# Modulation inside the chunk stage, and a wide top-2 search in the slots

### What does this kernel compute?

```python
mod = (_silu(L0_c) @ L0_wmod).reshape(L0_c.shape[0], 6, 1, -1)
sa, ca, ga, sb, cb, gb = (mod[:, 0], mod[:, 1], mod[:, 2], mod[:, 3], mod[:, 4], mod[:, 5])
ga = (2 * (ga >= 0) - 1) * jnp.maximum(jnp.abs(ga), 0.25)
...
h = _layernorm(x, axis=-1) * (1 + ca) + sa
x = x + ga * _L0_attn_ref(h, ...)
...
logits = jnp.einsum('btd,ed->bte', x, gate_w) + expert_bias
topk_logits, topk_idx = jax.lax.top_k(logits, TOP_K)
topk_w = jax.nn.softmax(topk_logits, axis=-1)
onehot = jax.nn.one_hot(topk_idx, E_TOT, dtype=x.dtype)
w = jnp.einsum('btk,btke->bte', topk_w, onehot)
```

### What does the change do?

The modulation stage is gone. The chunk stage loads the modulation weights into two buffers that it does not use until later, computes the shift and scale columns of the first layer by eight narrow products directly in transposed form, and computes the rows of both layers between the first tiles; the rows are stored from within the stage. TensorE waits for the identity and the projection weights, each with its own semaphore. In the slots, eight-wide maximum and index instructions per tile are replaced by operations over all 64 tiles at once: maximum, its lowest place, and the same again with the first place taken out. The exponential stands ahead of the weight loads in ScalarE's queue, and the numbers table is loaded first.

```diff
-def build_modulation(nc, d):
...
+        c_raw = sb("mod_c", [P, 2, HALVES * BATCH])
+        c_silu = sb("mod_c_silu", [P, 2, HALVES * BATCH])
+        mod_rows = [sb(f"mod_rows{l}", [BATCH, MODS]) for l in range(2)]
+        mod_tmp = sb("mod_tmp", [BATCH, 2, 2, DIM])
+        mod_weights = [whole[:, 0:HALVES * MODS].rearrange("p (k f) -> p k f", k=HALVES) for whole in (kk, qkd)]
...
-        CONSTS = 16 * (5 + 4 * BATCH)
+        CONSTS = 16 * 3
+        proj_in = sem("proj_in")
+        ident_in, c_in_sem, silued, columns_done, columns_ready = map(sem, ("ident_in", "mod_c_in", "mod_silued", "mod_columns_done", "mod_columns_ready"))
+        mod_multiplied, mod_copied, mod_order, gated, mod_stored = map(sem, ("mod_multiplied", "mod_copied", "mod_order", "mod_gated", "mod_stored"))
+        first_weights_in = sem("mod_first_weights_in")
+        mod_weights_in = [sem(f"mod_weights_in{l}") for l in range(2)]
+        SCALES = 2 * DIM
+
+        def load_mod(queue, l, k, columns, signal):
+            queue.dma_start(mod_weights[l][:, k, columns], d["wmod"][l].rearrange("(k p) n -> p k n", p=P)[:, k, columns]).then_inc(signal, 16)
...
+                def store_mod(l):
+                    sync.wait_ge(gated, at(l + 1))
+                    for b in range(BATCH):
+                        store_rows(d["mod"][l, b * GROUPS_PER_BATCH:(b + 1) * GROUPS_PER_BATCH, :].unsqueeze(0), l, b, GROUPS_PER_BATCH)
+                        if l == 1:
+                            store_rows(d["mod_steps"][b * steps_per_batch:(b + 1) * steps_per_batch, :].unsqueeze(0), l, b, steps_per_batch)
+
+                for l in range(2):
+                    sync.dma_start(c_raw[:, l, :], d["cT"][l]).then_inc(c_in_sem, 16)
                 load_x(0)
-                sync.dma_start(weights[:, :, :], d["w_proj"].rearrange("(k p) n -> p k n", p=P)).then_inc(consts, 16)
-                sync.dma_start(ident[:, :], d["ident"]).then_inc(consts, 16)
+                sync.dma_start(ident[:, :], d["ident"]).then_inc(ident_in, 16)
+                sync.dma_start(weights[:, :, :], d["w_proj"].rearrange("(k p) n -> p k n", p=P)).then_inc(proj_in, 16)
                 sync.dma_start(dt_bias[:, :], d["dt_bias"].partition_broadcast(P)).then_inc(consts, 16)
                 sync.dma_start(rate[:, 0, :], d["A_log"].partition_broadcast(P)).then_inc(consts, 16)
                 sync.dma_start(parity[:, :], d["parity"]).then_inc(consts, 16)
-                for b in range(BATCH):
-                    for n, m in enumerate((MOD_SA, MOD_CA)):
-                        for k in range(HALVES):
-                            column = d["mod"][0, b * GROUPS_PER_BATCH, m * DIM + k * P:m * DIM + (k + 1) * P]
-                            sync.dma_start(mod_T[:, b, n, k:k + 1], column.rearrange("(p a) -> p a", a=1)).then_inc(consts, 16)
                 load_x(1)
...
+                    if n in (5, 6):
+                        store_mod(n - 5)
...
-                pe.wait_ge(consts, at(CONSTS))
+                def mod_columns():
+                    pe.wait_ge(first_weights_in, at(32))
+                    pe.wait_ge(silued, at(1))
+                    for n, m in enumerate((MOD_SA, MOD_CA)):
+                        for half in range(HALVES):
+                            for k in range(HALVES):
+                                mm = pe.matmul(t2_ps[:, (n * HALVES + half) * BATCH:(n * HALVES + half + 1) * BATCH], mod_weights[0][:, k, m * DIM + half * P:m * DIM + (half + 1) * P],
+                                               c_silu[:, 0, k * BATCH:(k + 1) * BATCH], start=(k == 0), stop=(k == HALVES - 1), skip_group_check=True)
+                    mm.then_inc(columns_done, 1)
+
+                def mod_rows_of(l):
+                    if l == 0:
+                        pe.wait_ge(mod_weights_in[0], at(32))
+                    else:
+                        pe.wait_ge(mod_weights_in[1], at(32))
+                        pe.wait_ge(mod_copied, at(1))
+                    for n in range(MODS // 512):
+                        for k in range(HALVES):
+                            mm = pe.matmul(pair_ps[0:BATCH, n, :], c_silu[:, l, k * BATCH:(k + 1) * BATCH], mod_weights[l][:, k, n * 512:(n + 1) * 512],
+                                           start=(k == 0), stop=(k == HALVES - 1))
+                    mm.then_inc(mod_multiplied, 1)
...
+                mod_columns()
+                pe.wait_ge(ident_in, at(16))
                 turn(0, 0)
+                pe.wait_ge(proj_in, at(16))
                 single(1, turning_rows=False, pairing=False, solving=False)
+                mod_rows_of(0)
+                pe.wait_ge(columns_ready, at(2))
                 single(2, pairing=False, solving=False)
+                mod_rows_of(1)
+                pe.wait_ge(mod_copied, at(2))
                 single(3, solving=False)
...
-                act.wait_ge(consts, at(CONSTS))
-                act.activation(rate[:, 1, :], rate[:, 0, :], ACT.Exp).then_inc(rate_ready, 1)
+                for k in range(HALVES):
+                    load_mod(act, 0, k, slice(0, SCALES), first_weights_in)
+                act.wait_ge(c_in_sem, at(32))
+                act.activation(c_silu[:, :, :], c_raw[:, :, :], ACT.Silu).then_inc(silued, 1)
+                for k in range(HALVES):
+                    load_mod(act, 0, k, slice(SCALES, MODS), mod_weights_in[0])
+                for k in range(HALVES):
+                    load_mod(act, 1, k, slice(0, MODS), mod_weights_in[1])
+
+                def copy_mod(l):
+                    act.wait_ge(mod_multiplied, at(l + 1))
+                    act.copy(mod_rows[l][:, :].rearrange("b (n f) -> b n f", n=MODS // 512), pair_ps[0:BATCH, 0:MODS // 512, :]).then_inc(mod_copied, 1)
...
                 root(0)
+                act.wait_ge(columns_ready, at(2))
                 copy_turned(0)
                 for n in range(ITERATIONS):
+                    if n in (1, 2):
+                        copy_mod(n - 1)
                     if n + 1 < TILES:
                         copy_turned(n + 1)
+                    if n == 2:
+                        act.wait_ge(consts, at(CONSTS))
+                        act.activation(rate[:, 1, :], rate[:, 0, :], ACT.Exp).then_inc(rate_ready, 1)
...
+                def take_columns():
+                    vec.wait_ge(columns_done, at(1))
+                    turned_mod = t2_ps[:, 0:2 * HALVES * BATCH].rearrange("p (n k b) -> p n b k", n=2, b=BATCH)
+                    vec.tensor_copy(mod_T[:, :, 0, :], turned_mod[:, 0]).then_inc(columns_ready, 1)
+                    vec.tensor_scalar(mod_T[:, :, 1, :], turned_mod[:, 1], 1.0, None, ALU.add).then_inc(columns_ready, 1)
...
                 normalize_tile(0)
+                take_columns()
                 normalize_tile(1)
+                vec.memset(decay[:, :], 0.0).then_inc(cleared, 1)
+                vec.wait_ge(cleared, at(1))
+                vec.memset(view(decay[:, :], [DIM + 1, T], [T, HEADS]), 1.0).then_inc(cleared, 1)
+                vec.wait_ge(cleared, at(2))
+                vec.wait_ge(consts, at(CONSTS))
                 for n in range(ITERATIONS):
+                    if n in (3, 4):
+                        gate_mod(n - 3)
+                    if n == 4:
+                        vec.wait_ge(rate_ready, at(1))
...
-        best = sb("best", [P, TILES, 8])
-        best_at = sb("best_at", [P, TILES, 8], INT)
-        best_n = sb("best_n", [P, TILES, 8])
+        best = sb("best", [P, PICKS, TILES])
+        lowest = sb("lowest", [P, TILES])
...
+        at_best, without_first = weighted[:, 0, :, :], weighted[:, 1, :, :]
...
+                sync.dma_start(numbers[:, :], d["numbers"]).then_inc(numbers_in, 16)
...
+                act.wait_ge(gap_ready, at(1))
+                act.activation(gap[:, 1, :], gap[:, 0, :], ACT.Exp).then_inc(gap_exp, 1)
                 for e in range(E):
                     act.dma_start(weights[:, e, 0:W1].rearrange("p (k f) -> p k f", k=HALVES), d["ffn1_w1T"][e].rearrange("(k p) f -> p k f", p=P)).then_inc(weights_in, 16)
                     act.dma_start(weights[:, e, W1:].rearrange("p (c f) -> p c f", c=FC), d["ffn1_w2T"][e].rearrange("(c p) f -> p c f", p=P)).then_inc(weights_in, 16)
-                act.wait_ge(gap_ready, at(1))
-                act.activation(gap[:, 1, :], gap[:, 0, :], ACT.Exp).then_inc(gap_exp, 1)
...
-                for n in range(TILES):
-                    vec.max(best[:, n, :], logits[:, n, :]).then_inc(found, 1)
-                vec.wait_ge(found, at(TILES))
-                for n in range(TILES):
-                    vec.max_index(best_at[:, n, :], best[:, n, :], logits[:, n, :]).then_inc(found, 1)
-                vec.wait_ge(found, at(2 * TILES))
                 seq = Chain(vec, order)
-                vec.wait_ge(consts, at(96))
-                seq.tell(vec.tensor_tensor(gap[:, 0, :], best[:, :, 1], best[:, :, 0], ALU.subtract), gap_ready, 1)
```

(71 more changed lines are left out.)

### Where does the old version spend its time?

The page is one execution under the profiler, slowest core; times in us unless marked ns, Lnnn a source line. Parts: engine busy times, 40 slices in busy tenths (PEclk is TensorE's granted clock), DMA queues, the critical chain, the costliest instruction groups (busy, mean ns, idle before and its releaser), DMA issues. The chain is left out here.

```text
span 3310.5 us, 107730 instructions
## 1 busy us (share of the span) xinstructions
PE 2453.9 (74%) x42096; PEld 1819.2 (55%) x42096; DVE 2013.1 (61%) x5544; ACT 1330.2 (40%) x3183; POOL 980.1 (30%) x1247
## 2 busy tenths in 40 slices
PE   4988897347888884674677488888887169999990
PEld 2555555345555553553344355555555159999980
DVE  2377888945666663454821477777776665555547
ACT  2666675335666663442500144344443002222223
POOL 0222232113555552111000222222211016666650
PEclk7999998555555555877777699999997589999995
DMA  3357797774444435655289322222221612222218
GB/s 100 139 188 263 260 322 256 281 279 100 103 96 107 102 90 157 200 183 189 115 350 370 99 75 93 83 86 92 92 89 66 219 27 89 85 86 84 51 34 308
DMA packets 350551, 497.37 MB, mean 150 GB/s; under 512 B 119901, under 2 KB 269680, under 8 KB 345673
## 3 DMA queue, kind: packets, MB, share of 16 engines
q1 hardware_dynamic: 260040, 274.57, 25.7%
q0 software_dynamic: 67584, 177.02, 16.4%
q10 hardware_dynamic: 22784, 44.11, 3.6%
HBM read 311.69 MB, written 190.46 MB: 152 GB/s over the span
## 5 line engine op out<-in xcount | busy, mean ns | idle before, releaser
L1106 ACT ACTIVATE ss_write_ps<-ss_state,ss_gammas 128x64 f32<-128x64 f32 x1024 | 263.2, 302 | 196.6 <-DVE ss_state L1154 196.6
L2866 PE MATMUL se_up_ps<-se_xT,se_w 128*128 128x128 f32 x2176 | 266.5, 276 | 0.0
L477 PE MATMUL dc_rows_ps<-dc_weights,dc_hT 128*128 128x512 f32 x512 | 259.0, 630 | 7.6 <-ACT dc_rows L606 6.3
L2874 PE MATMUL se_y_ps<-se_w,se_aT 128*128 128x256 f32 x1088 | 257.2, 379 | 0.0
L2931 DVE COPY se_w<-mx_weights 128x2048 f32 x136 | 168.0, 1237 | 144.2 <-issue 132.7
L2866 PEld LDWEIGHTS se_up_ps<-se_xT,se_w 128*128 128x128 f32 x2176 | 255.1, 193 | 0.2 <-DVE se_w L2931 0.2
L2829 POOL DMA_INDIRECT scratch_picked<-se_y,se_give x136 | 200.5, 1475 | 67.7 <-issue 51.9
L2823 POOL DMA_INDIRECT se_xs<-scratch_h,se_take x136 | 141.6, 1041 | 256.5 <-DVE se_take L2948 240.8
L1154 DVE TENSOR_TENSOR ss_state<-ss_write_ps,ss_block_mask 128x128 f32<-128x128 f32 x512 | 129.9, 291 | 135.0 <-PE ss_write_ps L1071 135.0
L1028 POOL DMA_DIRECT2D scratch_solved_u<-ss_solved x256 | 135.8, 530 | 247.4 <-DVE ss_solved L1149 225.7
L1071 PE MATMUL ss_write_ps<-ss_solved,ss_k_rows 16*64 16x64 f32 x4096 | 180.9, 322 | 37.5 <-DVE ss_solved L1149 36.7
(11 more groups left out here) (393 smaller groups left out, 5548.0 us busy)
## 6 DMA issues: line engine op xcount, KB each, us to landing
scratch_rows<-dc_rows POOLq DMA_DIRECT2D x64, 512.0 KB, 6.5
scratch_vw<-dc_out POOLq DMA_DIRECT2D x64, 512.0 KB, 6.0
ex_w<-in_w_all SPq DMA_DIRECT2D x32, 1024.0 KB, 19.9
dc_c_rows<-scratch_rows SPq DMA_DIRECT2D x64, 384.0 KB, 5.7
w_first<-in_w_all SPq DMA_DIRECT2D x24, 1024.0 KB, 19.6
ss_wq_rows<-scratch_vw SPq DMA_DIRECT2D x128, 128.0 KB
scratch_picked<-wa_zeros ACTq DMA_DIRECT2D x32, 512.0 KB, 3.2
cb_y<-scratch_picked SPq DMA_DIRECT2D x32, 512.0 KB, 9.1
```

What stands on the lines that cost most here:

```text
L477: mm = pe.matmul(to, hT[i][:, k, :], weights[:, k, columns], start=(k == 0), stop=(k == HALVES - 1), skip_group_check=True)
L1106: ins = act.activation(write_ps[b][:, k, 0:WIDTH], state[b][:, k, :], ACT.Copy, scale=gammas[i][:, b, k, c:c + 1])
L2866: mm = pe.matmul(up_ps[i % 2][:, c * P:(c + 1) * P], w[i % (2 * AHEAD)][:, k * DFF + c * P:k * DFF + (c + 1) * P], xT[i % 2][:, k, :], sta ...
L2874: mm = pe.matmul(y_ps[i % 2][:, 0:DIM], aT[i % 2][:, c, :], w[i % (2 * AHEAD)][:, HALVES * DFF + c * DIM:HALVES * DFF + (c + 1) * DIM], st ...
```

### How fast was the old version?

| what | before |
| --- | --- |
| median of 3 runs | 3310.39 us (3307.71 to 3311.15) |
| the profiled execution's own time | 3312.24 us |
| its span | 3310.5 us |
| PE busy | 2453.9 us (74%) |
| DVE busy | 2013.1 us (61%) |
| ACT busy | 1330.2 us (40%) |
| DMA, mean over the span | 150 GB/s |

### Faster or slower?

New time over old: 0.9902, so faster.

The changed kernel took 3277.8 us (median of 4 runs, 3272.25 to 3283.11) against 3310.6 us before; the ratio is 0.9902, with a 95% interval of 0.9881 to 0.9924. It is faster by 32.8 us; 39 us were forecast. Measured again, beside other runs of the kernel before, it took 3279.3 us against 3309.2 us (ratio 0.9912, 0.9897 to 0.9928).

The account below looks back on a forecast made before the run. The prediction took chains of waits at the start and in the slots, not engine throughput, as the bound. From 3310.4 us it subtracted 23 for the start and 16.5 for the slots: about 3271 us, 8 in 10 between 3259 and 3283.

Parts of the forecast that it names:

- What bounds the kernel at the two places, a chain of waits: Kernel start and slots stage: TensorE has nothing to do there, so the chain of waits counts and no engine's throughput.
- The slots, about 16.5 us: Slots stage: search over 768 columns ends near 2596.5 us, exponential hides beneath its second half; gain about 16.5 us.
- The delayed weight loads do no harm: Slots stage: weight loads start some 12 us later, but need 47 us at 358 GB/s, done well before the stage's end.
- The start, about 21 us and taken as 23: Merged modulation at the kernel's start: 54.9 - 18 - 13 - 3, about 21 us gained; 23 taken for better load overlap.
- The row products, put at 13 us: Chunk stage's first tiles: modulation row products in TensorE's queue cost about 13 us, with some 3 us for their copies.
- That this lead reaches the end: From start to kernel end: the start's 23 us is subtracted in full from the whole time.

### Why was the prediction right in its range, and which step failed?

The main cause of the outcome is the removal of two waits. In the slots stage the exponential moved ahead of sixteen weight loads in ScalarE's queue, and VectorE no longer waits 14.1 us for it: with that move alone the stage fell from 117.1 to 103.0 us and the kernel from 3312.4 to 3299.3 us. At the start the modulation stage was merged into the chunk stage, and the first projection starts at 20.5 us in place of 54.9: with the merge alone the kernel took 3295.6 us against 3312.4 us. Together it is 3277.8 against 3310.6 us. The forecast was 3271 us, a gain of 39; the 6.8 us between lie within its range of 12 us to either side.

- *What bounds the kernel at the two places, a chain of waits.* Right. In the slots VectorE's busy time fell by 5.6 us and the stage by 16.8, of which 14.1 came with the wait alone.
- *The slots, about 16.5 us.* Right: 117.1 to 100.3 us. The forecast put the end of the search, where the weighing can begin, 13.8 us after the stage's first load; measured 12.6. Of the gain, 14.1 us comes with the exponential's place alone. The wide search alone shortened the stage by only 1.6 us, because the wait for the exponential grew from 14.1 to 16.1 us as the search became shorter. Behind the moved exponential the wide search is worth the remaining 2.7 us (103.0 less 100.3).
- *The delayed weight loads do no harm.* Right, though the delay was 8.8 us and not 12: the load rate was again 358 GB/s, it ended some 49 us before the stage, and the stage ended 16.8 us sooner.
- *The start, about 21 us and taken as 23.* Mis-sized in its terms, and near the 21 by their sum. The lead in the steady part of the chunk stage was 20.7 us; the 2 us added on top of the sum had no row behind them. The first load went out later than forecast, at 5.96 us and not 3, a term that no row had priced, and the first projection at 20.5 us and not 18. The row products, put at 13 us, took twice 5.3; with their copies they took 13.7 us of the lead (34.4 to 20.7) and not 16. That these two misses nearly cancel is luck.
- *That this lead reaches the end.* This is the step that failed. The lead was summed at full value, and 13.8 us of it reached the slots stage. About 5 us went in the tail of the chunk stage, from tile 63 to the next stage; the other 2 us lie within the spread between traces of the same code. About once in 128 products with their 128 weight loads TensorE stands still there with no wait named, unless it waits for data just then, and a packet of 16 KB on an instruction queue falls into such stops. The merge changed the number of instructions ahead, and these stops then came 2 and 4 products before the end of two solves, 3.4 and 4.0 us long. Two runs show it from both sides. 28 idle instructions in the kernel before, in a place where TensorE waited, put the stops at those same products: the tail went from 195.1 to 199.5 us and the kernel from 3309.2 to 3317.7 us. 16 instructions fewer in the changed kernel (half of the contraction of the column products left out) moved them to 6 and 4 products after a solve's start: the tail went from 200.3 to 194.4 us and the kernel from 3279.3 to 3269.4 us. There the whole gain is 39.7 us; that this is the 39 of the forecast is partly luck, as some 4 us of it come from a later stage, the delta outputs, that ran shorter there than in the kernel before.
- *What is left open.* The delta outputs stage took 269.6 to 270.3 us in three traces with the old start and 272.3 to 276.1 us in three with the new one; it took 273.0 with 28 idle instructions in the kernel before and 265.4 with 16 fewer in the changed kernel. That accounts for much of the rest of these two runs' differences; in the trace of the changed kernel it cost 2.8 us of the lead, of which a later stage gave 2.4 back. TensorE's idle there without a named wait was 26.7 us before, 28.4 with 28 idle instructions, 26.5 in the changed kernel and 24.2 with 16 fewer, too close to show the cause; that it is the same one is only argued. With the row products done twice, the lead was 5.5 us smaller at tile 20 and no smaller at tile 54; what made it good was not found. That kernel's gain in the end was 6 to 9 us smaller, and its delta outputs took 277.1 us; why they did is not shown, and a trace of the merge alone had 276.1 without any doubled products.

### What carries over to other kernels?

Look at what stands ahead of a small operation in its engine's queue: an exponential of 0.26 us behind sixteen load issues cost 14 us, and shortening the work before it took only 1.6 us off the stage until it was moved. When a stage is merged, follow the lead through the trace point by point, since it can be lost in code that the change does not touch, and compare several traces of the same code before a loss of a few us is believed. Where TensorE's program runs straight on without a loop, a few instructions more or less ahead of it are a change of their own; test them alone before a difference of some 10 us is put down to anything else.

### What did the runs show of the hardware that was not expected?

28 idle instructions, placed where TensorE waited for data, made the kernel slower by 8.5 us (ratio 1.0027, 1.0015 to 1.0038), and leaving out 16 made it faster by 9.9 us; each moved stops of 1.2 to 4.8 us inside TensorE's solves, and in the changed kernel a 16 KB packet on the instruction queue comes 2.0 to 3.1 us before the end of each. Of these 8.5 and 9.9 us, 4.4 and 5.9 are found in the stage with those solves. Semaphore increments on TensorE were not cheap: 235 of them moved its first product from 10.21 to 42.33 us, over 0.13 us each. Sixteen load issues took ScalarE's queue from 2582.67 to 2611.52 us before the change, single ones up to 4.25 us, while the DMA moved 358 GB/s.
